# A ring of four chunks for the gathered y rows, its first two chunks gathered one part earlier

### Which function is being tuned?

```python
def _L1_gnn_ref(H, edge_index, edge_attr, W1, b1, W2, b2, gamma, beta):
    src, dst = (edge_index[0], edge_index[1])      # dst is sorted, E = 25000
    Hj = H[src]
    feat = jnp.concatenate([Hj, edge_attr], axis=-1)
    h = jax.nn.gelu(feat @ W1 + b1, approximate=False)
    m = h @ W2 + b2
    agg = jax.ops.segment_sum(m, dst, num_segments=H.shape[0])
    x = H + agg
    mu = jnp.mean(x, axis=-1, keepdims=True)
    var = jnp.mean((x - mu) ** 2, axis=-1, keepdims=True)
    return (x - mu) * jax.lax.rsqrt(var + EPS) * gamma + beta

x = _layernorm(x + _L0_gnn_ref(x, edge_index, ...), axis=-1)
x = _layernorm(x + _L1_gnn_ref(x, edge_index, edge_attr_3, ...), axis=-1)
```

### What does the change do?

The y rows of the last part get a ring of four chunks in place of two, allocated ahead of both parts. GpSimd gathers chunks 0 and 1 at the end of the edge part, behind its gathers by source, and waits there for them to land. In the last part it gathers chunk 2 first, and then in turn c chunk c+3 in place of chunk c; the wait on `y_free` ahead of a gather of chunk c is for c-3 in place of c-1. The places of `z_free`, `done` and the scatters in GpSimd's order stay, behind the gather of their turn. VectorE's loop body is unrolled four times instead of twice (`turns_of`).

```diff
--- before.py
+++ after.py
@@ -51,6 +51,7 @@
 DC = N // (DP * DG)
 BARE_CHUNKS = {"g": 6, "n0": 18, "c1": 38, "n1": 18}
 RING = 4 * G
+AHEAD = 2
 SHARES = (48, 148)
 
 
@@ -125,6 +126,25 @@
 def tiles(c):
 
     return FIXED if isinstance(c, int) and c == C else G
+
+
+def turns_of(size, eng, n, depth, body, tallies=()):
+
+
+    def live(c):
+        return [0 <= c - k < n for k in range(depth + 1)]
+    for c in range(size):
+        body(c, c // 2, c % size, live(c))
+    turns = (n - size) // size
+    with eng.Fori(0, turns, 1) as i:
+        for tally, each in tallies:
+            tally.loop(i, size * each)
+        for k in range(size):
+            body(i * size + (size + k), i * (size // 2) + (size // 2 + k // 2), k, [True] * (depth + 1))
+    for tally, each in tallies:
+        tally.end(turns, size * each)
+    for c in range(size + size * turns, n + depth):
+        body(c, c // 2, c % size, live(c))
 
 
 def wait(eng, sem, value):
@@ -2359,6 +2379,13 @@
 
 
 def edge_network(nc, B):
+    with ExitStack() as both:
+        ys = [both.enter_context(B["nc"].sbuf_tensor(f"y_ring{n}", [P, G, D], F32)) for n in range(4)]
+        edge_rows(nc, B, ys)
+        edge_sums(nc, B, ys)
+
+
+def edge_rows(nc, B, y_ring):
 
 
     ps, rows_, big = B["ps"], B["rows_"], B["big"]
@@ -2372,7 +2399,7 @@
             sem(n) for n in ("own", "act_own", "attr_up", "sliced", "turned", "copied", "product", "summed"))
         dense = B["orders"]["d"]["space"][0:TH, 0:FIXED * P * 3].rearrange("p (a r k) -> p a r k", a=FIXED, k=3)
         turned_attr = [ps[6][:, 0:T], ps[6][:, T:2 * T], ps[7][:, D:D + T]]
-        big_in = [sem(f"big{n}") for n in range(G)]
+        big_in, ahead = [sem(f"big{n}") for n in range(G)], [sem(f"ahead{n}") for n in range(2)]
         attr = B["attr"]
         piece = [sb(f"piece{n}", [P, 4 * G]) for n in range(2)]
         below_up, clipped, mean_up, var_up, y_up, x_free = (
@@ -2393,6 +2420,14 @@
                 gp.indirect_dma_start(out=big[:, t, 0:D], out_offset=None, in_=B["mixed_m"],
                                       in_offset=bass.IndirectOffsetOnAxis(ap=B["src_start_t"][:, t:t + 1], axis=0))\
                   .then_inc(big_in[t % G], 16)
+            for c in range(AHEAD):
+                for g in range(G):
+                    t = c * G + g
+                    gp.indirect_dma_start(out=y_ring[c][:, g, :], out_offset=None, in_=B["mixed"],
+                                          in_offset=bass.IndirectOffsetOnAxis(ap=B["dst_start_t"][:, t:t + 1], axis=0))\
+                      .then_inc(ahead[c], 16)
+            for c in range(AHEAD):
+                gp.wait_ge(ahead[c], 16 * G)
 
         @block.sync
         def _(sp):
@@ -2506,6 +2541,11 @@
                     nc.scalar.activation(dev[:, :], sq[:, :], ACT.Sqrt, bias=B["eps"][:, 0:1], scale=1.0 / D).then_inc(var_up, 1)
             turns(act, C, 1, body, [(fin, 1)])
 
+
+def edge_sums(nc, B, ys):
+
+
+    ps, rows_, big = B["ps"], B["rows_"], B["big"]
     with phase(nc) as ctx:
         def sem(n):
             return semaphore(nc, ctx, "v_" + n)
@@ -2521,7 +2561,7 @@
         scattered = [sem(f"sc{n}") for n in range(G)]
         runs = RunSums(nc, ctx, B, "vr", None, B["tmp_all"][0:TH, 0:FIXED * P].rearrange("p (a r) -> p a r", r=P), "d")
         flipped, alone = sb("flipped", [P, G * D]), sb("alone", [P, G, D])
-        ys, y_beta, z, result = ([sb(f"{k}{n}", [P, G, D]) for n in range(2)] for k in ("y", "y_beta", "z", "result"))
+        y_beta, z, result = ([sb(f"{k}{n}", [P, G, D]) for n in range(2)] for k in ("y_beta", "z", "result"))
         mean = [sb(f"mean{n}", [P, G]) for n in range(2)]
         total, sq, dev, inv, u_total, u_mean, u_sq, u_dev, u_inv = (
             sb(n, [P, G]) for n in ("total", "sq", "dev", "inv", "u_total", "u_mean", "u_sq", "u_dev", "u_inv"))
@@ -2540,9 +2580,10 @@
             fin.after(vec.tensor_scalar(B["absent"][:, 0:T], B["dst_start_t"][:, :], float(ABSENT), None, ALU.is_equal))
             fin.after(vec.tensor_scalar(B["absent"][0:TH, T:T + FIXED], B["d_fix_start"][0:TH, :], float(ABSENT), None, ALU.is_equal))
 
-            def body(c, pair, slot, live):
+            def body(c, pair, place, live):
                 newest, second, third, oldest = live
-                other = 1 - slot
+                slot = place % 2
+                other, y = 1 - slot, ys[(place + 3) % 4]
                 if third:
                     dve.wait_ge(var_up, c - 1)
                     vec.reciprocal(inv[:, :], dev[:, :]).then_inc(roots_up, 1)
@@ -2558,17 +2599,17 @@
 
                     dve.wait_ge(alone_in, c * 16)
                     for arrived in y_in[0:n]:
-                        dve.wait_ge(arrived, c * 16)
+                        wait(dve, arrived, (c - AHEAD) * 16)
                     for g in range(n):
-                        ins = vec.scalar_tensor_tensor(out=ys[other][:, g, :], in0=alone[:, g, :],
+                        ins = vec.scalar_tensor_tensor(out=y[:, g, :], in0=alone[:, g, :],
                                                        scalar=B["absent"][:, bass.ds(c * G + (g - G), 1)],
-                                                       in1=ys[other][:, g, :], op0=ALU.mult, op1=ALU.add)
+                                                       in1=y[:, g, :], op0=ALU.mult, op1=ALU.add)
                     fin.after(ins)
                     dve.sem_inc(alone_free, 1)
-                    vec.tensor_tensor(y_beta[other][:, 0:n, :], ys[other][:, 0:n, :], wide(beta, n), ALU.add)
+                    vec.tensor_tensor(y_beta[other][:, 0:n, :], y[:, 0:n, :], wide(beta, n), ALU.add)
                     for g in range(n):
                         ins = vec.scalar_tensor_tensor(out=z[other][:, g, :], in0=z[other][:, g, :], scalar=1.0,
-                                                       in1=ys[other][:, g, :], op0=ALU.mult, op1=ALU.add,
+                                                       in1=y[:, g, :], op0=ALU.mult, op1=ALU.add,
                                                        accum_out=total[:, g:g + 1])
                     fin.after(ins)
                     dve.sem_inc(y_free, 1)
@@ -2603,7 +2644,7 @@
                 if newest and tiles(c) != G:
                     dve.wait_ge(product, c)
                     runs.cross(dve, ps[1], flipped)
-            turns(dve, C + 1, 3, body, [(fin, 5)])
+            turns_of(4, dve, C + 1, 3, body, [(fin, 5)])
 
         @block.tensor
         def _(pe):
@@ -2677,25 +2718,28 @@
         def _(gp):
             def gather(c):
                 for g in range(G):
-                    wait(gp, y_in[g], 16 * c)
+                    wait(gp, y_in[g], 16 * (c - AHEAD))
                     t = c * G + g
-                    gp.indirect_dma_start(out=ys[c % 2][:, g, :], out_offset=None, in_=B["mixed"],
+                    gp.indirect_dma_start(out=ys[c % 4][:, g, :], out_offset=None, in_=B["mixed"],
                                           in_offset=bass.IndirectOffsetOnAxis(ap=B["dst_start_t"][:, t:t + 1], axis=0))\
                       .then_inc(y_in[g], 16)
 
             def gather_fixed():
                 for a in range(FIXED):
-                    wait(gp, y_in[a], 16 * C)
+                    wait(gp, y_in[a], 16 * (C - AHEAD))
                     gp.indirect_dma_start(out=ys[0][0:TH, a, :], out_offset=None, in_=B["mixed"],
                                           in_offset=bass.IndirectOffsetOnAxis(ap=B["d_fix_start"][0:TH, a:a + 1], axis=0))\
                       .then_inc(y_in[a], 16)
-            for c in range(C + 4):
+            def bring(c):
                 if c <= C:
-                    wait(gp, y_free, c - 1)
+                    wait(gp, y_free, c - 3)
                 if c < C:
                     gather(c)
                 elif c == C:
                     gather_fixed()
+            bring(AHEAD)
+            for c in range(C + 4):
+                bring(c + 3)
                 if c >= 4:
                     scattered_chunk(gp, scattered, z_free, c - 4)
                 if 3 <= c < C + 3:
```

### Where does the old version spend its time?

One profiled execution on the slowest core, in us unless ns is written; L12 is line 12 of the kernel. 1 busy time (PEld: TensorE's weight loads), 2 busy tenths in 40 slices (PEclk: granted clock), 3 DMA queues, 4 the chain that ended last, 5 costly groups with the idle time before them and its releaser, 6 DMA issues. The chain is left out here.

```text
span 3567.0 us, 38516 instructions
## 1 busy us (share of the span) xinstructions
PE 1379.2 (39%) x4538; PEld 836.7 (23%) x4538; DVE 2666.8 (75%) x12392; ACT 1820.7 (51%) x7247; POOL 2358.7 (66%) x2420
## 2 busy tenths in 40 slices
PE   0011221001553563555540355477774443333331
PEld 0001100000222551222210122355552111333221
DVE  7885664432997995999988599488785886777775
ACT  0000231400884223888863388388885886555553
POOL 7775773767775545777761477377775775577776
PEclk9997555555777886777765677688885555555665
DMA  2212442031554653444431454354542444555552
GB/s 59 62 52 91 129 133 49 27 123 45 151 155 122 195 170 82 133 132 129 131 102 77 154 157 143 99 147 146 149 146 86 147 152 137 97 98 97 100 100 49
DMA packets 239683, 406.14 MB, mean 114 GB/s; under 512 B 54230, under 2 KB 162444, under 8 KB 238026
## 3 DMA queue, kind: packets, MB, share of 16 engines
q1 hardware_dynamic: 156498, 255.04, 20.9%
q0 software_dynamic: 78208, 140.93, 19.2%
q10 hardware_dynamic: 4856, 8.93, 0.8%
HBM read 230.49 MB, written 177.24 MB: 114 GB/s over the span
## 5 line engine op out<-in xcount | busy, mean ns | idle before, releaser
L1516 POOL DMA_INDIRECT big<-sums,s_dstart_i x392 | 375.0, 957 | 138.1 <-issue 128.9
L2350 POOL DMA_INDIRECT out_rows<-g_result,s_scatter x196 | 207.8, 1060 | 89.5 <-issue 57.8
L2682 POOL DMA_INDIRECT v_y<-mixed,dst_gather x196 | 188.9, 964 | 90.5 <-issue 43.0
L2350 POOL DMA_INDIRECT out_rows<-v_result,d_scatter x196 | 196.8, 1004 | 73.7 <-issue 55.1
L910 POOL DMA_INDIRECT gd_ring<-in_x,dst_gather x196 | 185.5, 946 | 89.8 <-issue 56.7
L1461 POOL DMA_INDIRECT back<-record,edge_of x196 | 190.0, 969 | 82.7 <-issue 56.4
L616 POOL DMA_INDIRECT big<-in_x,src_gather x196 | 191.0, 974 | 67.7 <-issue 61.3
L2393 POOL DMA_INDIRECT big<-mixed_m,src_gather x196 | 188.1, 960 | 67.0 <-issue 59.4
L1104 POOL DMA_INDIRECT big<-hidden,src_start_i x196 | 187.6, 957 | 63.6 <-issue 57.9
L1107 POOL DMA_INDIRECT aj<-hidden_aj,dst_start_i x196 | 187.9, 959 | 59.7 <-issue 57.6
L1645 PE MATMUL psum<-s_space,big 128*128 128x128 f32 x588 | 116.6, 376 | 237.5 <-DVE s_space L1638 158.5
(11 more groups left out here) (638 smaller groups left out, 6710.1 us busy)
## 6 DMA issues: line engine op xcount, KB each, us to landing
zc_x<-in_x SPq DMA_DIRECT2D x38, 625.0 KB
out_rows<-zc_result SPq DMA_DIRECT2D x38, 625.0 KB
zn_x<-in_x SPq DMA_DIRECT2D x36, 625.0 KB
out_rows<-zn_result SPq DMA_DIRECT2D x36, 625.0 KB
sums<-big SPq DMA_DIRECT2D x12, 1848.0 KB, 10.3
hidden<-h_hid SPq DMA_DIRECT2D x28, 462.0 KB
x_dst<-gd_ring SPq DMA_DIRECT2D x28, 448.0 KB
hr_keys<-sorted_keys SPq DMA_DIRECT2D x28, 448.0 KB
```

The source lines that it names most:

```text
L1516: gp.indirect_dma_start(out=big[:, t, :], out_offset=None, in_=B["sums"][layer], in_offset=bass.IndirectOffsetOnAxis(ap=B["s_dstart_i"][:, ...
L2350: gp.indirect_dma_start(out=B["out"], out_offset=bass.IndirectOffsetOnAxis(ap=B[name][:, t:t + 1], axis=0), in_=result[c % 2][:, g, :], in ...
L2682: gp.indirect_dma_start(out=ys[c % 2][:, g, :], out_offset=None, in_=B["mixed"], in_offset=bass.IndirectOffsetOnAxis(ap=B["dst_start_t"][: ...
```

### How fast was the old version?

| | |
|---|---|
| median of three runs | 3575.32 us (3570.4 to 3579.25) |
| the profiled execution's own time | 3568.7 us |
| its span in the profile | 3567.0 us |
| busy, share of the span | VectorE 75%, GpSimd 66%, ScalarE 51%, TensorE 39% |
| y gathers of the last part | 196 issues, 188.9 us busy, 964 ns each |
| result scatters of the last part | 196 issues, 196.8 us busy, 1004 ns each |

### What happened to the run time?

New time over old: 1.003, so close to no change.

The changed kernel takes 3583.26 us (median of 20 runs, 3577.4 to 3589.71) against 3571.94 us for the kernel before in the same comparison: a ratio of 1.003, 95% interval 1.0024 to 1.0036. It is 11 us slower, where 49 us slower had been forecast. The profiled execution's span is 3578.6 us, 11.6 us above the 3567.0 us of before. One profile stands for each kernel here, and single executions of one kernel lie up to 7 us from its median, so a difference of one or two microseconds between two profiles shows nothing by itself.

What follows compares the result with a forecast made beforehand. A new loop of waits between GpSimd's gathers and VectorE's result step was to bound the last part: 43 us, plus 3 us at the hand-over and 3 us for the first turns, 49 us more, gives 3624 us, range 3600 to 3645.

Steps and rivals of the forecast that it cites:

- The loop of waits: Last part, turns 4 to 24: gathers alternate with VectorE's y and result steps, 20.1 us a turn against 18.05, 43 us.
- the hand-over: Border of edge and last parts: 14 gathers fit almost wholly into GpSimd's idle time, with 3 us of delay allowed.
- 10.95 us summed: VectorE's share of a last-part turn, result step to next mean: 13.14 us less 1.83 and 0.36 us of idle time.
- The 0.2 us for signals: Last part, each turn: about 0.2 us for signals between GpSimd and VectorE, added to the turn's 20.1 us.
- the 8.9 us: Last part, each turn: GpSimd's seven gathers take 8.9 us, and only behind them does it raise `z_free`.
- The 17.5 us of issues: End of the edge part: issuing 14 gathers there takes GpSimd about 17.5 us, moved out of the last part.
- the 20.1 us gap: GpSimd's idle time behind the edge part's last source gathers, 20.1 us, taken to hold the 14 gathers almost wholly.
- The 17.5 us taken from GpSimd lie off the path: Last part: 14 gathers fewer, about 17.5 us of GpSimd's work, were taken to save no time.
- The strongest other side, 3561 us: Last part: VectorE's waits do not bind, GpSimd stays saturated with 14 gathers fewer: 3575 - 17.5 + 3 us; faster 0.05.

Runs made afterwards that it cites:

- the fourth experiment: The changed kernel with `z_free` raised behind the sixth scatter of the turn in place of ahead of the first: 3611.48 us in a single run.

### Why was the prediction wrong?

The direction was right, slower, but the time came out 11 us above the kernel before and not 49 us, outside the range of 3600 to 3645 us. The loop of waits that carried the forecast did not form; the hand-over, allowed 3 us, is what cost.

**The main cause of the measured outcome** is the hand-over between the two parts. The 14 gathers, the landing of their rows and GpSimd's drain (at its end, at 3033.8 us, comes the barrier's first signal) stand in a chain at the end of the edge part: 17.7 us of issues, 6.2 us to the end of the wait, 8.5 us of drain and 1.4 us of barrier. The last part's first gather comes 33.7 us behind the last gather by source, where it came 20.1 us behind it. These 13.6 us are set against only 3.7 us that the last part became shorter; the rest of the 11.6 us between the two profiles, 1.7 us, lies ahead of the border. With no gathers ahead and only the ring, the kernel took 3576.0 us (the kernel before: 3572.4); with seven gathers ahead 3573.7 us, the drain then ending at about the time when the stores and the barrier would have let the part end anyhow; with 14, 3583.3 us. With the 14 and the wait for their rows moved to the last part it took 3580.7 us, and the last part began 28.2 us behind the last gather by source. So of the 11.3 us by the medians 3.6 go with the ring alone and 7.7 with the 14 gathers ahead.

**The step that carried the sum: a loop of waits, 43 us.** The prediction said that GpSimd raises `z_free`, the signal VectorE needs before it writes a chunk of results, only when its seven gathers have been executed, 8.9 us after the first, so that gathers and VectorE's result step take turns and each turn grows by 2.05 us. VectorE does wait for the signal (53.3 us in 20 turns), and its part of the loop was sized well (10.95 us summed, 10.8 us seen). The 0.2 us for signals stood on no row; in the turn shown above the signal's row is at 3251.7 us and VectorE's step starts at 3251.74. What failed is the 8.9 us. The sequencer raises the signal 0.1 us after the last scatter of the turn before has landed, 1.1 to 2.9 us after the first gather starts, with one to three of the turn's seven gathers begun (the turns between 3100 and 3500 us). The loop is then about 14 us long, an estimate from these figures, and hides inside GpSimd's own 18 us of issues: in the middle turns GpSimd never waits for VectorE. The sign stood in the trace of before: GpSimd's drain began at 2994.1 us, ahead of the last four gathers that come before it in program order. When `z_free` was moved behind the sixth scatter, the signal came at 5.1 to 7.4 us, the turn went to 18.94 us and the kernel took 3611.5 us in a single run, 28 us more. So a loop through this signal can set the pace when the signal is late. But even then seven executed gathers were not a part of it: it ran through VectorE's `done`, 3.4 us in which the sequencer issued six scatters, and VectorE's 10.8 us, and half of the 28 us came from the last six turns.

**The hand-over, allowed 3 us.** It cost 13.6 us. The 17.5 us of issues were right (17.7), and so was the 20.1 us gap they go into. But the gap was read as free time, while it already held GpSimd's drain, 7.3 us behind its last work; and the rows took 6.2 us more to land. This is the term that was mis-sized, by 10.6 us.

**The 17.5 us taken from GpSimd lie off the path.** Against the kernel before this is nearly what came out, 3.7 us, but for another reason. The turns in the middle hold seven gathers and seven scatters in both kernels, so nothing is saved there. What is saved at the start comes back as waiting at the end. The deeper lead has GpSimd issue more gathers ahead of its first scatter, in time that used to be idle: 21.9 us of waits in the first turns before, 15.3 us in the changed kernel. But more gathers ahead of the first scatter leave more turns of scatters alone at the end, and in them VectorE sets the pace: three new waits there, of 5.1 to 5.4 us. Against the kernel with the ring alone the 14 gathers are not off the path: its last part took 553.5 us, and 543.4 us with them gone, 10.1 us less.

What the ring costs by itself is open. With it alone the kernel was 3.6 us slower than before, and with a break of 0.6 us in VectorE's work besides, which brought GpSimd's turn back to 18.03 us, it was still 5.3 us slower (ratio 1.0013, 1.0004 to 1.0022). In the first of these the loss stands in longer instructions (9.2 us, with 2.9 us less idle time), in the second in idle time (8.1 us more), 23.4 us of it in three waits of the last turns. That the last turns are its cause is read from the timelines; no run moved them alone. The four unrolled turns of VectorE's loop came with the ring in every run and were not tried apart.

**The strongest other side, 3561 us,** took the waits as not binding, which was so, and GpSimd as saturated with 14 gathers fewer. It failed by the same two terms, the hand-over (13.6 us where it too allowed 3) and the waits of the last turns, which left 3.7 of its 17.5 us.

### What carries over to other kernels?

Before work is moved into an engine's idle time at the end of a part, look at what its sequencer does there: here a drain that had been hidden came, with 8.46 us, behind the gathers put ahead of it. `z_free`, which GpSimd raises between instructions, was timed in these traces by its sequencer and what that waits for, 1.1 to 2.9 us behind the start of seven gathers that take 8.8 us (3249.19 to 3258.01 in the turn shown), and not by the engine's work; so a loop of waits must be summed with the signal's own time from the trace. And in this stage, where one engine issues all gathers and scatters, gathering further ahead did not shorten the turns (18.27 us against 18.03); it moved the idle time from the first turns to the last.

### What did the runs show of the hardware?

**GpSimd's sequencer runs ahead of the engine.** `z_free` stands behind a turn's seven gathers in program order, and comes as early as 1.07 us after the start of the first, so six have not begun then; in the 21 turns between 3100 and 3500 us it is four to six. What sets that time is the landing of a scatter, 0.1 us earlier. With the signal moved behind the sixth scatter it came at 5.09 us in three turns, when the fifth gather had just begun: two gathers and six scatters, eight issues, were ahead of the engine. So the six of the fourth experiment's theory are not a limit.

**GpSimd's drain at the end of a part** took 7.9 us (seven gathers ahead) and 8.5 us (14) when its sequencer had waited for the rows. When it had not, it ended 7.3 us behind the last issue with no gathers ahead, in three kernels alike (the one before, and the ring alone without and with the break), and 9.3 us behind it with 14.

**Long scatters under VectorE's y step.** In the changed kernel seven scatters took 1.58 to 1.92 us in place of 0.98. One of them on the timeline of the changed kernel, between VectorE's two steps:

```profile
3240.88 1.92 DVE L2604 SCALAR_TENSOR_TENSOR y_ring<-v_alone,absent,y_ring 128x128 f32<-128x128 f32 x7
...
3241.76 1.90 POOL L2370 DMA_INDIRECT out_rows<-v_result,d_scatter  x1 [0.30 <-issue]
...
3242.96 1.09 DVE L2609 TENSOR_TENSOR v_y_beta<-y_ring,psum 128x896 f32<-128x896 f32 x1 [0.15 <-DVE y_ring L2604]
```

All seven began 0.85 to 1.22 us ahead of the `y_beta` step and ended about 0.7 us into it, and in all of them the y step had followed the z step with no gap. In the kernel before, where the y step mostly waited for its rows (19 waits, 44.1 us, between 3100 and 3500 us), one scatter took that long, 1.88 us. With a break of 0.6 us ahead of the y step none did, and seven scatters went from 7.29 to 6.99 us on the mean. Why a gap ahead of the y step is enough to avoid the hold-up, and what in the y step brings it, no run here shows.

**A loop of four unrolled turns stalls at its branch.** In the changed kernel, every fourth turn, VectorE stood for 3.3 to 3.7 us ahead of its first step, waiting for nothing that the profile shows:

```profile
3238.81 0.20 DVE L2589 RECIPROCAL v_inv<-v_dev 128x7 f32<-128x7 f32 x1 [3.51 <-issue]
```

Five of these make 17.3 us between 3100 and 3500 us; with two unrolled turns the kernel before had 2.1 us there in all. In the turn shown the row of the loop's branch (line 139) is at 3235.2 us and the next row of that line at 3238.7; the first of the five has them at 3163.1 and 3166.8 us, the last at 3455.3 and 3458.8. The packets of the DMA queue that the page calls instruction (q14) went from 91 to 118 over the span, and from 5 to 33 between 3100 and 3500 us, though no row shows that one of them ended a stall. In the changed kernel the stall lies mostly in VectorE's slack: with the break ahead of the y step the stalls were still 16.9 us, and GpSimd's turn was 18.02 us, as in the kernel before (18.03). Four of the seven long scatters began 3 us behind such a stall. With `z_free` raised late, when VectorE had no slack, a turn with a stall took 20.9 to 21.9 us against 17.9 to 18.6 without. Its price in time was not measured by itself.
